# Coarse angles on ScalarE, one mask instruction and a new order of table work in an S4D plus LoRA-FFN kernel

## The chip, the cores and the metric

The kernel runs on one core of a Trainium2 chip, as one program written out by hand for five engines and their queues: TensorE (PE), VectorE (DVE), ScalarE (ACT), GpSimd (POOL) and SyncE (SP, which only issues DMAs here). The metric is the device time of one execution in microseconds (us), lower is better; the median of 3 runs before the change is 204.18 us.

## The reference, cut to what matters

```
# H = 32 heads, N = 64 modes, L = 512, u is x (128, 32, 512), length = itok (128,)
u_m    = u * (arange(L) < length)
A      = -exp(log_A_real) + 1j * A_imag;  dtA = A * exp(log_dt)
K      = 2 * real(sum_n C * (exp(dtA) - 1) / A * exp(dtA * l))        # one kernel row per head
c      = (causal convolution of u_m[h] with K[h], plus u_m * D) * mask
y      = c @ W_base.T + b_base + sum over 4 experts of alpha_e * (c @ A_e.T) @ B_e.T * 2
alpha  = softmax(log(prior) + router logits)                          # over the 4 active experts
out    = x + y
```

The convolution runs over the head axis' inner index; in the kernel the axis named L lies on partitions and the batch of 128 in the free direction, or the reverse after a product.

## The kernel before, in words

**Tables.** The powers of exp(dtA) for lag l = 16a + b are split in a fine part (b, 16 values) and a coarse part (a, 32 values). Each is a decay (`amp`, real powers, built by doubling in `decays` on POOL, L387) times a sine of an angle. An angle is counted in turns, `turn[:, 0]` per fine step and `turn[:, 1]` per coarse step; times the index, plus an offset, less its nearest whole number (rounded by adding and subtracting `MAGIC`), then ACT's Sin. For the fine angles: `fine_turns`, `fine_offset`, `fine_whole`, `fine_rest` (L584 to L594, DVE). For the coarse angles: multiply and add on POOL (L360, L364) or one Identity activation per head on ACT (`coarse_angles`, L445), then `coarse_whole` and `coarse_rest`. Then the coefficient `coef` is multiplied in (`fine_rotate`, `fine_join`) and decays and sines are joined (`fine_side`, `coarse_side`). PE multiplies coarse by fine tables (`k_products`, L820), the result `k_sb` is stored to `kpad` in DRAM and read back in the shape of a Toeplitz block `t_raw`, one load per head.

**Two batches.** `BATCHES` cuts the heads in 0 to 7 (before the first convolution can start) and 8 to 31 ("late", done beside the first steps of the main pipeline, needed from head 8 on). `EARLY` and `MIDDLE` say which late heads' coarse angles ACT makes at which place (8 to 16, 17 to 23); POOL makes 24 to 31.

**Main pipeline.** It has a step per head s, every engine in program order. Values go through PE in pairs: a number is split in a rounded part (`_hi`, ACT) and its rest (`_lo`), and each product is three matmuls (hi hi, hi lo, lo hi). In step s: PE convolves head s (12 matmuls, L866), then does the FFN products of head s-1 in two banks (12 and 12 matmuls, L880), a transpose (L890) and the expert products of head s-2 (L897). DVE adds the residual of head s-3 (`o_sb`, L742), does the softmax pieces of head s-2 (L751 to L763), masks the convolution of head s (L768) and makes `c_lo` (L787); POOL makes `u_lo` and `t_lo` (L380, L384) for the heads from 2 on; ACT rounds and does Exp. Buffers are double: a convolution of head h waits for `c_lo` of head h-2, the first FFN bank of head h for `o_sb` of head h-2. The table work for late heads is hung in steps 0 to 4, at fixed places among the DVE instructions, and its products in step 4 of PE, its output `late_k_out` at the end of step 4 of DVE, its four stores at the end of step 4 of SP.

**Ahead of step 0** DVE makes u_lo of head 0, the rest `w_lo` of the weights (L712, four of 512 columns and a tail, L724), the mask (L715, four instructions, one per block of 128 rows), t_lo of head 0 in two pieces (L717, L720), t_lo of head 1 (L726), and the late fine angles. POOL makes u_lo of head 1, the late decays and eight heads of late coarse angles.

Of the kernel before, what the change touches and what calls it, by code (L numbers as in the profile page):

```python
# [62 lines left out]
def s4d_lora_ffn(nc, u_in, x_in, modes_in, d_in, len_in, act_in, wt_in, bias_in, la_in, lb_in, rw_in,  # L63
# [6 lines left out]
    with ExitStack() as ctx:  # L70
# [236 lines left out]
        def _(pool):  # L307
# [58 lines left out]
            pool.wait_ge(turn16_ready, 1)  # L366
            coarse_turns(hs, done).then_inc(pool_step, 1)
            pool.wait_ge(pool_step, done + 2)
            P_.tensor_scalar(sin_c[:, hs], ang_c[:, hs], MAGIC, 1.0, ALU.add, ALU.mult).then_inc(pool_step, 1)
            pool.wait_ge(pool_step, done + 3)  # L370
            P_.tensor_scalar(sin_c[:, hs], sin_c[:, hs], -MAGIC, 1.0, ALU.add, ALU.mult).then_inc(whole_ready, 1)
            done += 3
# [149 lines left out]
        def _(dve):  # L522
# [199 lines left out]
            t_f = did(fine_offset(late))  # L722
            dve.wait_ge(w_hi_ready, J + 1)
            V.tensor_tensor(w_lo[:, :, L:], pick_a_ps, w_hi[:, :, L:].bitcast(f32), ALU.subtract).then_inc(w_ready, 1)  # L724
            dve.wait_ge(t_hi_ready, 2)
            V.tensor_tensor(t_lo[:, 1], t_raw[:, 1], t_hi[:, 1].bitcast(f32), ALU.subtract).then_inc(t_lo_ready, 1)  # L726
            after(t_f)
            t_f = did(fine_whole(late))
            after(t_f)
# [239 lines left out]
```

## Time and profile before

| | us |
|---|---|
| median of 3 runs (204.09 to 204.19) | 204.18 |
| the profiled execution | 204.0 |
| its span, first to last instruction | 202.2 |
| PE busy in it | 184.8 |
| DVE busy | 122.8 |
| first FFN matmul of head 0 starts | 29.36 |
| first FFN matmul of head 3 starts | 46.13 |

1.8 us of the profiled execution lie outside the span. The page's busy strips show PE at 9 tenths or more from the tenth of 40 slices (45.5 us) to the last but one, and 4 to 9 before; the granted TensorE clock is at full (1.00) in every stretch up to 62 us and 0.99 after it. So the main loop is a PE loop with about 5.3 us a head, and the first 46 us are where other engines are waited for. The names in the rows below are those of the kernel; "x4" behind a row says that it merges four instructions, from the start of the first to the end of the last.

### The profile page before, as it was taken

The numbers are of one execution on the slowest core, as the hardware profiler recorded it, in microseconds if no ns is written. First come the engines' busy times: TensorE is split into PE (matmuls) and PEld (weight loads), VectorE is DVE, ScalarE is ACT, GpSimd is POOL, SyncE is SP. The second block draws the span as 40 slices with busy tenths as digits, with TensorE's granted clock in tenths as the row PEclk, the third lists the DMA queues.
The fourth block names the chain that finished last, engine by engine and source line by source line (L and its number), as shares of the span: only waits on it lengthen the run. The fifth ranks groups of instructions, "written<-read, shape, count | busy, mean of one in ns | idle before, by whom it ended". The sixth has DMA issues, their size and how long they took to land.

```text
span 202.2 us, 4455 instructions
## 1 busy us (share of the span) xinstructions
PE 184.8 (91%) x1346; PEld 175.1 (87%) x1346; DVE 122.8 (61%) x340; ACT 97.6 (48%) x290; POOL 94.9 (47%) x101
## 2 busy tenths in 40 slices
PE   0679469998999999999999999999999999999992
PEld 0377259988999999999999999999999999999991
DVE  4998998985545555555555555555555555555553
ACT  2369477544354444455555445544554444444331
POOL 4856804962455555555555444444444445555000
PEclk9999999999999999999999999999999999999997
DMA  4930753373496756666656666666666575743332
GB/s 110 254 123 12 251 156 107 85 227 107 113 352 192 246 160 212 191 197 188 200 199 205 188 188 194 207 207 207 207 193 219 181 212 181 206 158 104 104 105 107
DMA packets 20949, 35.68 MB, mean 176 GB/s; under 512 B 3482, under 2 KB 4282, under 8 KB 20812
## 3 DMA queue, kind: packets, MB, share of 16 engines
q1 hardware_dynamic: 20940, 35.57, 57.0%
q8 instruction: 4, 0.07, 0.1%
q14 instruction: 5, 0.04, 0.1%
HBM read 27.09 MB, written 8.47 MB: 176 GB/s over the span
## 4 chain that ended last, share of the span: by engine, by line
PE 75%; DVE 19%; issue 2%; ACT 1%; DMA 1%; DVEq 0%
PE ffn_ps L880 44%; PE conv_ps L866 25%; PE ffn_ps L897 4%; DVE w_lo L712 2%; PE zt_ps L890 2%; DVE sin_f L677 1%; DVE conv_ps L768 1%; DVE o_sb L742 1%; DVE amp L686 1%; DMA modes<-modes_in 1%; DVE mask L715 1%; DVE c_lo L787 1%; DVE sin_f L680 1%; DVE ex_q L552 1%; ACT c_hi L510 1%
## 5 line engine op out<-in xcount | busy, mean ns | idle before, releaser
L380 POOL TENSOR_TENSOR u_lo<-u_raw,u_hi 128x512 fp32r<-128x512 f32 x31 | 40.9, 1319 | 85.4 <-ACT u_hi L427 82.3
L880 PE MATMUL ffn_ps<-w_hi,c_hi 128*128 128x292 f32 (+1 forms) x256 | 78.3, 306 | 2.8 <-DVE c_lo L787 1.8
L880 PE MATMUL ffn_ps<-w_hi,c_lo 128*128 128x292 f32 (+1 forms) x256 | 74.0, 289 | 0.0
L880 PE MATMUL ffn_ps<-w_lo,c_hi 128*128 128x292 f32 (+1 forms) x256 | 73.6, 288 | 0.0
L880 PEld LDWEIGHTS ffn_ps<-w_hi,c_hi 128*128 128x128 f32 x256 | 48.2, 188 | 3.4 <-issue 3.2
L880 PEld LDWEIGHTS ffn_ps<-w_lo,c_hi 128*128 128x128 f32 x256 | 48.4, 189 | 0.0
L880 PEld LDWEIGHTS ffn_ps<-w_hi,c_lo 128*128 128x128 f32 x256 | 48.1, 188 | 0.0
L787 DVE TENSOR_TENSOR c_lo<-conv_ps,c_hi 128x512 fp32r<-128x512 f32 x32 | 22.1, 691 | 41.8 <-ACT c_hi L510 41.8
L384 POOL TENSOR_TENSOR t_lo<-t_raw,t_hi 128x512 fp32r<-128x512 f32 x30 | 40.0, 1335 | 0.5 <-ACT t_hi L431 0.5
L501 ACT ACTIVATE z_t<-zt_ps 98x128 fp32r<-98x128 f32 x32 | 8.9, 277 | 42.4 <-PE zt_ps L890 42.4
L866 PE MATMUL conv_ps<-u_hi,t_lo 128*128 128x512 f32 (+1 forms) x124 | 25.0, 323 | 0.0
L866 PE MATMUL conv_ps<-u_lo,t_hi 128*128 128x512 f32 (+1 forms) x124 | 24.9, 322 | 0.0
L866 PE MATMUL conv_ps<-u_hi,t_hi 128*128 128x512 f32 (+1 forms) x124 | 23.4, 311 | 0.0
L742 DVE TENSOR_TENSOR o_sb<-ffn_ps,x_sb 128x512 f32<-128x512 f32 x32 | 22.1, 690 | 1.2 <-PE ffn_ps L897 0.9
L866 PEld LDWEIGHTS conv_ps<-u_hi,t_hi 128*128 128x128 f32 x124 | 21.0, 189 | 1.5
L768 DVE TENSOR_TENSOR conv_ps<-conv_ps,mask 128x512 f32<-128x512 f32 x32 | 22.0, 687 | 0.0
L866 PEld LDWEIGHTS conv_ps<-u_lo,t_hi 128*128 128x128 f32 x124 | 20.6, 189 | 1.4
L866 PEld LDWEIGHTS conv_ps<-u_hi,t_lo 128*128 128x128 f32 x124 | 20.6, 189 | 1.4
L484 ACT ACTIVATE expd<-logit,neg_max 128x4 f32<-128x4 f32 x32 | 9.5, 297 | 24.2 <-DVE neg_max L753 24.1
L431 ACT ACTIVATE t_hi<-t_raw 128x512 fp32r<-128x512 f32 x31 | 19.5, 628 | 2.1 <-DMA t_raw<-kpad 2.1
L510 ACT ACTIVATE c_hi<-conv_ps 128x512 fp32r<-128x512 f32 x32 | 19.0, 592 | 2.6 <-DVE conv_ps L768 2.6
L427 ACT ACTIVATE u_hi<-u_raw 128x512 fp32r<-128x512 f32 x32 | 20.0, 628 | 0.3 <-DMA u_raw<-u_in 0.3
(141 smaller groups left out, 184.9 us busy)
## 6 DMA issues: line engine op xcount, KB each, us to landing
u_raw<-u_in SPq DMA_DIRECT2D x32, 256.0 KB, 3.4
x_sb<-x_in SPq DMA_DIRECT2D x32, 256.0 KB, 3.1
out<-o_sb SPq DMA_DIRECT2D x32, 256.0 KB, 2.1
t_raw<-kpad SPq DMA_DIRECT2D x31, 256.0 KB, 3.7
w_raw<-wt_in SPq DMA_DIRECT2D x1, 1024.0 KB, 6.9
lb<-lb_in SPq DMA_DIRECT2D x1, 256.0 KB
la<-la_in SPq DMA_DIRECT2D x1, 256.0 KB
t_raw<-kpad SPq DMA_DIRECT2D x1, 192.0 KB, 3.5
```

What stands on the lines that cost most here:

```text
L380: P_.tensor_tensor(u_lo[:, p], u_raw[:, p], u_hi[:, p].bitcast(f32), ALU.subtract).then_inc(u_lo_ready, 1)
L384: P_.tensor_tensor(t_lo[:, p], t_raw[:, p], t_hi[:, p].bitcast(f32), ALU.subtract).then_inc(t_lo_ready, 1)
L427: A.activation(u_hi[:, p], u_raw[:, p], ACT.Copy).then_inc(u_hi_ready, 1)
L431: A.activation(t_hi[:, p], t_raw[:, p], ACT.Copy).then_inc(t_hi_ready, 1)
L484: nc.scalar.activation(expd[:, p], logit[:, p], ACT.Exp, bias=neg_max[:, p], accum_out=exp_sum[:, p]).then_inc(exp_ready, 1)
L501: nc.scalar.activation(z_t[0:LORA_K, p], zt_ps[0:LORA_K, 0:P], ACT.Copy).then_inc(zt_ready, 1)
L510: nc.scalar.activation(c_hi[:, p], conv_ps[:, p], ACT.Copy).then_inc(c_hi_ready, 1)
L742: V.tensor_tensor(o_sb[:, q].rearrange("p (a n) -> p a n", a=2), ffn_ps[:, q, :, 0:HALF], x_sb[:, q].rearrange("p (a n) -> p a n", a=2), A ...
L768: V.tensor_tensor(conv_ps[:, p], conv_ps[:, p], mask[:, :, :].rearrange("p j b -> p (j b)"), ALU.mult).then_inc(c_ready, 1)
L787: V.tensor_tensor(c_lo[:, p], conv_ps[:, p], c_hi[:, p].bitcast(f32), ALU.subtract).then_inc(c_lo_ready, 1)
L866: mm = nc.tensor.matmul(conv_ps[:, p, d * P:], t[:, p, d * P:(d + 1) * P], u[:, p, 0:L - d * P], start=(n == 0 and d == 0), stop=(n == 2 a ...
L880: mm = nc.tensor.matmul(ffn_ps[:, p, bank, 0:cols.stop - cols.start], cc[:, p, j * P:(j + 1) * P], w[:, j, cols], start=(n == 0 and j == 0 ...
```

## The change

It has seven parts, each short.

1. Coarse angles of heads 0 to 7: made by ACT with eight Identity activations ahead of the first sines, no longer by four POOL instructions; the rounding (`coarse_whole`, which POOL did in two) becomes a DVE instruction, behind `prod[:, 1]`; `coarse_rest` moves back behind `tmp[6]`.
2. Coarse angles of late heads: `MIDDLE` goes from 24 to 19, `EARLY` goes. ACT makes 8 to 18 in one piece ahead of the first `t_hi`, POOL makes 19 to 31, ahead of the late decays.
3. POOL's late decays wait for t_lo of head 0 (`t_lo_ready` 1).
4. DVE ahead of step 0: the `w_lo` tail moves up, the mask is one instruction over 512 columns, `fine_offset` and `fine_whole` move ahead of the second piece of t_lo of head 0.
5. t_lo of head 1 moves from ahead of step 0 into step 0, between mask and c_lo of head 0.
6. `coarse_whole` moves behind c_lo of head 0, `coarse_rest` ahead of c_lo of head 1, `coarse_side` from the end of step 3 into step 4 between mask and `c_lo`; the two `lora_b` instructions move one place back (the second into step 2, behind `z_rows`).
7. The late products on PE move to the end of step 4, `late_k_out` into step 5 ahead of `c_lo`, the four stores on SP into step 5, ahead of the store of `out`.

```diff
@@ POOL
-            pool.wait_ge(turn16_ready, 1)
-            coarse_turns(hs, done).then_inc(pool_step, 1)
...
-            P_.tensor_scalar(sin_c[:, hs], ang_c[:, hs], MAGIC, 1.0, ALU.add, ALU.mult).then_inc(pool_step, 1)
...
-            P_.tensor_scalar(sin_c[:, hs], sin_c[:, hs], -MAGIC, 1.0, ALU.add, ALU.mult).then_inc(whole_ready, 1)
...
             split_u(1, 1)
+            coarse_turns(slice(MIDDLE, H), done).then_inc(late_coarse_ready, 1)
+            done += 1
+            pool.wait_ge(t_lo_ready, 1)
             done = decays(*BATCHES[1], done)
-            coarse_turns(slice(MIDDLE, H), done).then_inc(late_coarse_ready, 1)
             pool.wait_ge(t_lo_ready, 2)
@@ ACT
+            act.wait_ge(turn16_ready, 1)
+            coarse_angles(*BATCHES[0])
             fine_sines(0)
             coarse_sines(0)
...
-            act.wait_ge(turn16_ready, 1)
-            coarse_angles(BATCHES[1][0], EARLY)
+            coarse_angles(BATCHES[1][0], MIDDLE)
             act.wait_ge(first_block_loaded, 16)
...
-            coarse_angles(EARLY, MIDDLE)
@@ DVE, mask
-            for j in range(J):
-                V.tensor_scalar(mask[:, j], len_i[:, :], const[:, C_STEP + j:C_STEP + j + 1], None, ALU.is_gt).then_inc(mask_ready, 1)
+            V.tensor_tensor(mask[:, :, :], len_i[:, :].rearrange("p (o b) -> p o b", o=1).broadcast_to([P, J, B]),
+                            const[:, C_STEP:C_STEP + J].rearrange("p (j o) -> p j o", o=1).broadcast_to([P, J, B]),
+                            ALU.is_gt).then_inc(mask_ready, 1)
@@ DVE, steps
+                if not inner and s == 2:
+                    b_rows = slice(LORA_K - 2, LORA_K)
...
                     if not inner and s == 0:
-                        dve.wait_ge(coarse_ready, MIDDLE - BATCHES[1][0])
-                        dve.wait_ge(late_coarse_ready, 1)
-                        table_step[0] = did(coarse_whole(late))
+                        dve.wait_ge(t_hi_ready, 2)
+                        V.tensor_tensor(t_lo[:, 1], t_raw[:, 1], t_hi[:, 1].bitcast(f32), ALU.subtract).then_inc(t_lo_ready, 1)
                     if not inner and s == 1:
...
+                        after(table_step[0])
+                        coarse_rest(late).then_inc(ang_ready, 1)
...
+                    if not inner and s == 4:
+                        dve.wait_ge(sin_ready, 4)
+                        coarse_side(late).then_inc(table_ready, 1)
+                    if not inner and s == 5:
+                        late_k_out()
...
-                if not inner and s == 3:
-                    dve.wait_ge(sin_ready, 4)
-                    coarse_side(late).then_inc(table_ready, 1)
-                if not inner and s == 4:
-                    late_k_out()
@@ PE
-                if not inner and s == 4:
-                    pe.wait_ge(table_ready, 4)
-                    k_products(late_k_ps, 2, G)
...
                 step(s, s % 2, False)
+                if s == 4:
+                    pe.wait_ge(table_ready, 4)
+                    k_products(late_k_ps, 2, G)
```

On POOL, behind the first decays: `amp` is the table of powers, `ang_c` the coarse angles of late heads. Before:

```order
L380 TENSOR_TENSOR u_lo<-u_raw,u_hi 128x512 [waits u_hi_ready,u_lo_ready]
L393 TENSOR_TENSOR amp<-amp 128x2x24
L393 TENSOR_TENSOR amp<-amp 128x2x24x2 [waits pool_step]
L393 TENSOR_TENSOR amp<-amp 128x2x24x4 [waits pool_step]
L393 TENSOR_TENSOR amp<-amp 128x2x24x8 [waits pool_step]
L393 TENSOR_TENSOR amp<-amp 128x24x15 [waits pool_step]
L360 TENSOR_TENSOR ang_c<-turn,const 128x256 [waits pool_step]
L364 TENSOR_SCALAR ang_c<-ang_c,const 128x256 [waits pool_step]
```

and now:

```order
L374 TENSOR_TENSOR u_lo<-u_raw,u_hi 128x512 [waits u_hi_ready,u_lo_ready]
L360 TENSOR_TENSOR ang_c<-turn,const 128x416
L364 TENSOR_SCALAR ang_c<-ang_c,const 128x416 [waits pool_step]
L387 TENSOR_TENSOR amp<-amp 128x2x24 [waits t_lo_ready]
L387 TENSOR_TENSOR amp<-amp 128x2x24x2 [waits pool_step]
L387 TENSOR_TENSOR amp<-amp 128x2x24x4 [waits pool_step]
L387 TENSOR_TENSOR amp<-amp 128x2x24x8 [waits pool_step]
L387 TENSOR_TENSOR amp<-amp 128x24x15 [waits pool_step]
```

The angles, 1.6 times as wide, now stand ahead of the powers, and the powers behind a wait for DVE.

On DVE, from the `w_lo` instructions to the first two `c_lo`, before:

```order
L715 TENSOR_SCALAR mask<-len_i,const 128x128 [waits len_loaded]
L715 TENSOR_SCALAR mask<-len_i,const 128x128 x3
L717 TENSOR_TENSOR t_lo<-t_raw,t_hi 128x128 [waits first_block_hi]
L585 TENSOR_TENSOR ang_f<-turn,const 128x384
L720 TENSOR_TENSOR t_lo<-t_raw,t_hi 128x384 [waits t_hi_ready]
L588 TENSOR_SCALAR ang_f<-ang_f 128x384 [waits dve_step]
L724 TENSOR_TENSOR w_lo<-ffn_ps,w_hi 128x4x36 [waits w_hi_ready]
L726 TENSOR_TENSOR t_lo<-t_raw,t_hi 128x512 [waits t_hi_ready]
L591 TENSOR_SCALAR sin_f<-ang_f 128x2x384 [waits dve_step]
L594 TENSOR_TENSOR ang_f<-ang_f,sin_f 128x2x384 [waits dve_step]
L768 TENSOR_TENSOR conv_ps<-conv_ps,mask 128x512 [waits conv_done,bias_ready,mask_ready]
L579 TENSOR_SCALAR sin_c<-ang_c 128x768 [waits late_coarse_ready,coarse_ready]
```

and now:

```order
L712 TENSOR_TENSOR w_lo<-ffn_ps,w_hi 128x4x36 [waits w_hi_ready]
L714 TENSOR_TENSOR mask<-len_i,const 128x512 [waits len_loaded]
L581 TENSOR_TENSOR ang_f<-turn,const 128x384
L719 TENSOR_TENSOR t_lo<-t_raw,t_hi 128x128 [waits first_block_hi]
L584 TENSOR_SCALAR ang_f<-ang_f 128x384 [waits dve_step]
L587 TENSOR_SCALAR sin_f<-ang_f 128x2x384 [waits dve_step]
L725 TENSOR_TENSOR t_lo<-t_raw,t_hi 128x384 [waits t_hi_ready]
L590 TENSOR_TENSOR ang_f<-ang_f,sin_f 128x2x384 [waits dve_step]
L769 TENSOR_TENSOR conv_ps<-conv_ps,mask 128x512 [waits conv_done,bias_ready,mask_ready]
L773 TENSOR_TENSOR t_lo<-t_raw,t_hi 128x512 [waits t_hi_ready]
L790 TENSOR_TENSOR c_lo<-conv_ps,c_hi 128x512 [waits c_hi_ready]
L575 TENSOR_SCALAR sin_c<-ang_c 128x768 [waits late_coarse_ready,coarse_ready]
```

Between the second piece of t_lo of head 0 and the first mask multiplication (L768, now L769) stood five instructions, and one stands there now.

## Rows read from the trace of the kernel before

**Rows 1.** The page, part 1: busy us, share of the span, instructions.

```profile
PE 184.8 (91%) x1346; PEld 175.1 (87%) x1346; DVE 122.8 (61%) x340; ACT 97.6 (48%) x290; POOL 94.9 (47%) x101
```

**Rows 2.** Chain that ended last, in order of time: start us, us, what.

```profile
27.16 0.70 DVE conv_ps L768
...
43.31 2.07 DVE amp L686
45.38 0.61 DVE o_sb L742
46.13 1.86 PE ffn_ps L880 x12
47.99 0.53 PE pick_ps L820 x43
```

**Rows 3.** Timeline of DVE, 8 to 15 us: start us, us, instruction.

```profile
8.19 0.22 DVE L631 SCALAR_TENSOR_TENSOR ex_q<-ex_q,ex_r 128x64 f32<-128x64 f32 x1
...
8.54 0.64 DVE L635 SCALAR_TENSOR_TENSOR ex_q<-ex_q,ex_r 128x64 f32<-128x64 f32 x1
...
9.91 0.39 DVE L644 TENSOR_SCALAR ex_bits<-ex_k 128x64 int32<-128x64 f32 x1
...
14.64 0.42 DVE L686 TENSOR_TENSOR amp<-amp,sin_c 128x256 f32<-128x256 f32 x1
```

**Rows 4.** Timeline of POOL, 8 to 10 us.

```profile
8.34 0.75 POOL L360 TENSOR_TENSOR ang_c<-turn,const 128x256 f32<-128x256 f32 x1 [0.38 <-DVE turn L629]
```

**Rows 5.** Timeline of ACT, 17 to 22 us.

```profile
17.15 2.85 ACT L445 ACTIVATE ang_c<-const,turn 128x32 f32<-128x32 f32 x9
21.19 0.31 ACT L463 ACTIVATE t_hi<-t_raw 128x128 fp32r<-128x128 f32 x1 [1.19 <-DMA t_raw<-kpad]
```

**Rows 6.** Timeline of DVE and POOL, narrow windows from 16.5 to 25 us.

```profile
16.79 0.68 DVE L712 TENSOR_TENSOR w_lo<-w_raw,w_hi 128x512 fp32r<-128x512 f32 x1
16.88 1.73 POOL L380 TENSOR_TENSOR u_lo<-u_raw,u_hi 128x512 fp32r<-128x512 f32 x1 [3.09 <-DVE u_lo L706]
...
16.79 2.37 DVE L712 TENSOR_TENSOR w_lo<-w_raw,w_hi 128x512 fp32r<-128x512 f32 x2
...
18.57 4.42 POOL L393 TENSOR_TENSOR amp<-amp 128x48 f32<-128x48 f32 x5
...
20.51 1.79 DVE L715 TENSOR_SCALAR mask<-len_i,const 128x128 f32<-128x128 int32 x4
...
22.23 0.91 DVE L717 TENSOR_TENSOR t_lo<-t_raw,t_hi 128x128 fp32r<-128x128 f32 x1
...
23.95 0.55 DVE L720 TENSOR_TENSOR t_lo<-t_raw,t_hi 128x384 fp32r<-128x384 f32 x1
...
25.70 0.55 DVE L591 TENSOR_SCALAR sin_f<-ang_f 128x768 f32<-128x768 f32 x1
```

**Rows 7.** Timeline of ACT, DVE and POOL, 29 to 39 us.

```profile
29.13 0.95 DVE L582 TENSOR_TENSOR ang_c<-ang_c,sin_c 128x768 f32<-128x768 f32 x1
...
32.07 1.28 ACT L484 ACT_TABLE_LOAD   x1
...
35.34 2.09 DVE L677 TENSOR_TENSOR sin_f<-sin_f,coef 128x768 f32<-128x768 f32 x1
...
36.57 2.02 POOL L384 TENSOR_TENSOR t_lo<-t_raw,t_hi 128x512 fp32r<-128x512 f32 x1
...
38.92 0.68 DVE L742 TENSOR_TENSOR o_sb<-ffn_ps,x_sb 128x512 f32<-128x512 f32 x1
```

**Rows 8.** Timeline of PE, 25 to 33 us.

```profile
25.36 0.27 PE L853 MATMUL conv_ps<-u_hi,t_lo 128*128 128x128 f32 x1
...
29.36 0.37 PE L880 MATMUL ffn_ps<-w_hi,c_hi 128*128 128x292 f32 x1 [1.82 <-DVE c_lo L787]
...
32.45 0.75 PE L866 MATMUL conv_ps<-u_hi,t_hi 128*128 128x512 f32 x4
```

**Rows 9.** Timeline of SP's queue, 50 to 53 us.

```profile
50.49 1.82 SPq L269 DMA_DIRECT2D kpad<-k_sb  x4
```

More of the change, by code:

```diff
@@ L20 @@
 BATCHES = ((0, 8), (8, H))
-EARLY, MIDDLE = 17, 24
+MIDDLE = 19
 ET, E, R = 16, 4, 8
@@ L364, in coarse_turns @@
                 return P_.tensor_scalar(ang_c[:, hs], ang_c[:, hs], const[:, C_OFF:C_OFF + 1], 1.0, ALU.add, ALU.mult)
[L366 to L372 removed]
             pool.wait_ge(inv_a2_ready, 1)
+            pool.wait_ge(pool_step, done)
             P_.tensor_tensor(gain[:, :, :], gain[:, :, :],
@@ L665, in _ @@
             t_p = did(V.tensor_tensor(prod[:, 1], gain[:, 1:3], pair(tmp[5]), ALU.mult))
+            dve.wait_ge(coarse_ready, BATCHES[0][1])
+            t_c = did(coarse_whole(hs))
             after(t_e)
             t_n = did(V.tensor_tensor(tmp[6][:, :], cos_less_one, em1[:, :], ALU.add))
+            after(t_c)
+            coarse_rest(hs).then_inc(ang_ready, 1)
             after(t_n)
@@ L712, in _ @@
                 V.tensor_tensor(w_lo[:, j, 0:L], w_raw[:, j], w_hi[:, j, 0:L].bitcast(f32), ALU.subtract).then_inc(w_ready, 1)
+            dve.wait_ge(w_hi_ready, J + 1)
+            V.tensor_tensor(w_lo[:, :, L:], pick_a_ps, w_hi[:, :, L:].bitcast(f32), ALU.subtract).then_inc(w_ready, 1)
             dve.wait_ge(len_loaded, 16)
-            for j in range(J):
-                V.tensor_scalar(mask[:, j], len_i[:, :], const[:, C_STEP + j:C_STEP + j + 1], None, ALU.is_gt).then_inc(mask_ready, 1)
+            V.tensor_tensor(mask[:, :, :], len_i[:, :].rearrange("p (o b) -> p o b", o=1).broadcast_to([P, J, B]),
+                            const[:, C_STEP:C_STEP + J].rearrange("p (j o) -> p j o", o=1).broadcast_to([P, J, B]),
+                            ALU.is_gt).then_inc(mask_ready, 1)
+            t_f = did(fine_turns(late))
             dve.wait_ge(first_block_hi, 1)
             V.tensor_tensor(t_lo[:, 0, 0:P], t_raw[:, 0, 0:P], t_hi[:, 0, 0:P].bitcast(f32), ALU.subtract).then_inc(first_block_lo, 1)
-            t_f = did(fine_turns(late))
+            after(t_f)
+            t_f = did(fine_offset(late))
+            after(t_f)
+            t_f = did(fine_whole(late))
             dve.wait_ge(t_hi_ready, 1)
@@ L721, in _ @@
             after(t_f)
[L722 to L729, printed above, removed]
             fine_rest(late).then_inc(ang_ready, 1)
-            dve.wait_ge(mask_ready, J)
+            dve.wait_ge(mask_ready, 1)
             dve.wait_ge(bias_ready, 1)
@@ L765, in step @@
                     residual(s - 3)
+                if not inner and s == 2:
+                    b_rows = slice(LORA_K - 2, LORA_K)
+                    V.scalar_tensor_tensor(lora_b[b_rows, :], lora_b[b_rows, :].bitcast(f32), const[b_rows, C_LAST:C_LAST + 1],
+                                           b_raw[b_rows, :], ALU.mult, ALU.add).then_inc(lora_b_ready, 1)
                 if here(s, inner):
@@ L785, in step @@
                         fine_side(late).then_inc(table_ready, 1)
+                    if not inner and s == 4:
+                        dve.wait_ge(sin_ready, 4)
+                        coarse_side(late).then_inc(table_ready, 1)
+                    if not inner and s == 5:
+                        late_k_out()
                     dve.wait_ge(c_hi_ready, s + 1)
@@ L788, in step @@
                 if not inner and s == 0:
-                    after(table_step[0])
-                    coarse_rest(late).then_inc(ang_ready, 1)
+                    dve.wait_ge(coarse_ready, MIDDLE)
+                    dve.wait_ge(late_coarse_ready, 1)
+                    table_step[0] = did(coarse_whole(late))
                 if not inner and s == 1:
-                    b_rows = slice(LORA_K - 2, LORA_K)
-                    V.scalar_tensor_tensor(lora_b[b_rows, :], lora_b[b_rows, :].bitcast(f32), const[b_rows, C_LAST:C_LAST + 1],
-                                           b_raw[b_rows, :], ALU.mult, ALU.add).then_inc(lora_b_ready, 1)
+                    dve.wait_ge(lora_b_hi, 2)
+                    lo_rows = slice(2 * E * R, 3 * E * R)
+                    V.scalar_tensor_tensor(lora_b[lo_rows, :], pick_ps[lo_rows, :], SCALING, lora_b[lo_rows, :].bitcast(f32),
+                                           ALU.mult, ALU.subtract).then_inc(lora_b_ready, 1)
                 if not inner and s == 2:
@@ L906, in step @@
                     ffn(s - 1, q, 1, range(J), inner)
-                if not inner and s == 4:
-                    pe.wait_ge(table_ready, 4)
-                    k_products(late_k_ps, 2, G)
                 if here(s - 2, inner):
```

10 lines of the change are left out of this document (2 added, 8 removed).

## The prediction

> **What bounds the kernel now.** I read the page first: PE is busy 91% of the span, DVE 61% [rows 1]. The chain in order of time shows where DVE is what the rest waits for: but for the last residual, ahead of 46.13 us, where the first FFN bank of head 3 starts [rows 2]. From there PE follows PE with about 5.3 us a head to the end. So the change can only move the start of that run. Everything below asks one thing: how much earlier than 46.13 does that bank start? Each microsecond there is one at the end (the profiled run is 204.0 us, its span 202.2, the median 204.18; I subtract from the median).
>
> Ahead of 46.13 PE waits in three places. It waits for the first Toeplitz block and its t_lo (DVE's L717 at 22.23, L720 at 23.95 [rows 6]); between the last matmul of head 0's convolution, which ends at 25.63, and the first FFN matmul at 29.36 [rows 8], since DVE comes to the mask multiplication only at 27.16 [rows 2]; and it waits 0.8 us up to 46.13, for the residual of head 1 (0.61), which stood behind `coarse_side` (2.07) [rows 2]. The timelines of DVE and POOL show a fourth thing, which decides how much can be won: they hinder each other. The second `w_lo` ended at 19.16 (16.79 + 2.37), while the first took 0.68 alone; POOL's u_lo began at 16.88, took 1.73 and ended at 18.61, so the second w_lo did its 0.55 only behind it [rows 6]. In the same way L635 took 0.64 beside a POOL instruction of 0.75 [rows 3, 4], where its like, L631, took 0.22 [rows 3]; and `fine_rotate` took 2.09, of which POOL's u_lo held it off for 1.2, while POOL's t_lo behind it took 2.02 [rows 7]. Instructions that read or write PSUM, as L742 with 0.68 [rows 7], don't show it. I treat it as a turn taken: a DVE instruction with two SBUF inputs, or the short ones of the front, waits for the POOL instruction that runs, and the other way round.
>
> The Trainium skill, "GPSIMD Engine Reference", section 1 Specifications, says the same of the SBUF interfaces: shared with VectorE, with contention for DVE instructions in a 2-port mode or with two SBUF inputs. It speaks against part 2 of the change, which puts POOL's widened angles beside `w_lo`; were the rule not to hold there, the sum would be that of the second case below.
>
> **The change part by part.**
>
> Part 1, the front. Four POOL instructions go from 8.34 to 10.9. What DVE lost to them: L635 0.42, L644 0.19 (0.39 against the 0.20 of its kind), and 0.2 each on L591 and L648, which ran beside POOL in the same way; about 1.0 us [rows 3, 4]. What DVE gets: one rounding of 256 columns, 0.28 by scaling the 0.55 of 768 columns [rows 6], up to 0.45 if it meets the first decays; and these, being 1 us earlier too, still cover the products. The last of the front, `fine_rotate`, then escapes the last of them (0.2). ACT's eight Identities: 9 took 2.85, so 0.31 apart and 2.5 for eight [rows 5]; from 8.3 to 10.85. The rounding wants them at about 11.15, so they just fit; if ACT were 0.3 later, the front would lose that. Sum: -1.0 + 0.35 - 0.2 = -0.85; bounds -0.3 (the rounding at 0.45, ACT late by 0.3, nothing at rotate) and -1.1 (nothing but the 1.0 lost, with ACT's Identities no further apart). `coarse_side`, which ended at 15.06 [rows 3], ends at 14.2. Everything on k_sb, its store and reload follows: the first block is rounded at 20.35 instead of 21.19 [rows 5]. ACT's eleven late angles, 3.5 us from 16.95, end at 20.4, so they cost nothing; a larger gain at the front would meet them.
>
> Parts 2 and 4, DVE up to t_lo of head 0. `w_lo` starts at 15.94 (16.79 - 0.85). By turns: first to 16.6; POOL's u_lo to 17.75; second to 18.3; POOL's multiplication of 416 columns, between the 0.75 of 256 [rows 4] and 1.2, taken as 0.95, to 19.25; third to 19.8; POOL's add 0 to 0.5, taken as 0.3; fourth to 20.65. That is no earlier than the present 20.59: the gain of the front is eaten, because two long POOL instructions take the place of short ones. From there POOL is silent, as the decays wait (part 3). Tail 0.22; mask one instruction of 512 columns at the 0.62 of a `w_lo` without its overlap, where four took 1.79 in turns with the decays [rows 6]; fine turns 0.47; first t_lo 0.25 in place of 0.91 [rows 6]; offset 0.32; rounding 0.48; second t_lo 0.55 [rows 6]. Start of the first t_lo 21.9 instead of 22.23; end of the second 23.5 instead of 24.50. So -1.0 here, bounds -0.4 (POOL's add held in full and 1.2 for the multiplication) and -1.9 (no turns at all; then the second block's t_hi, 22.84 - 0.85, binds). PE ends the convolution of head 0 at 24.65 instead of 25.63 [rows 8].
>
> Part 5, step 0. `fine_rest` (0.86) ends at 24.3, ahead of the convolution, so the mask starts when PE is done, at 24.75 instead of 27.16 [rows 2]. Behind it t_lo of head 1, which PE now waits for with its last four matmuls of head 1: 25.35 to about 25.95, with the decays' third instruction in between. c_hi ends at 26.1, c_lo at 26.8, and FFN of head 0 starts at 26.95 instead of 29.36 [rows 8]: -2.4. If t_lo meets the 0.9 us instruction of the decays instead, -1.7. The convolution of head 1 is done by then; its four matmuls need 0.65 behind t_lo.
>
> Part 3 and 6, steps 0 to 2. The late decays (4.42 in turns [rows 6], about 3.2 alone) start at 23.6 and end near 28.2. Queued behind them on POOL are u_lo and t_lo of head 2, for which PE waits in step 2. DVE: `coarse_whole` to 27.3, mask of head 1 to 27.9, `coarse_rest` from 28.15 to 29.0 (it took 0.95 from 29.13 [rows 7]), so the late sine and the Exp table load (1.28) start at 29.95 instead of 32.07 [rows 7]. POOL: u_lo of head 2 to 30.15, t_lo to 31.4. PE: 3.09 behind 26.95 (29.36 to 32.45 [rows 8]) is 30.05, its t_lo is asked for at 31.3; a stall of 0.1 to 0.2. From table load to `fine_rotate` it was 3.27 [rows 7]; now the second `lora_b`, which used to lie in the table load's shadow, stands in that stretch: +0.6. So rotate starts at 33.8 instead of 35.34; it meets POOL's u_lo of head 3, is done at 35.25, and the residual of head 0 starts at 36.8 by a pass with clean turns, 37.9 where rotate and join each meet a full POOL instruction. I take 37.0 instead of 38.92 [rows 7]: -1.9. PE alone would want it at 36.4, so about 0.6 to 1 us of the -2.4 is given back on DVE here. x_sb and the loads of t of heads 2 to 4 are asked for 1 us or more after landing and hide.
>
> Part 6, step 4. From the residual of head 0 the old pattern repeats to the residual of head 1, but `coarse_side` is gone from in front of it (2.07 [rows 2]). The residual of head 1 is then 1 us early, PE's convolution of head 4 is what is late, and the bank of head 3 starts without its stall: 0.9 more. `coarse_side` in step 4 lies between the mask (44.2) and a c_lo that waits for ACT's c_hi until 46: at 0.85 alone or 2.07 in turns it is hidden there; without that cover it would cost its length. Its table is wanted by PE at 46.8, 1.5 us later.
>
> Part 7. PE's 0.53 [rows 2] stay, only later; DVE's `late_k_out` (0.25) lies in the wait for c_hi. SP now blocks in step 5 on k_sb until about 50.2 and issues four stores in 1.82 [rows 9], about as early as now (50.49), but with the loads of head 7 ahead of them. Queued behind are the store of head 2, the load of x for head 4 and u and t of head 8. These are wanted at about 57.5, and land near 56.5 and 58.3; the last may hold ACT by 0.1 us, as the load of head 7 does now. Nothing counted.
>
> Sum at the bank of head 3: 46.13 - 1.9 - 0.9 = 43.3, -2.8 us. 204.18 - 2.8 = 201.4.
>
> **The rivals.**
>
> Light turns (chance 0.15): POOL's angles beside `w_lo` cost nothing and DVE is 0.6 us earlier at t_lo. For it: short POOL instructions sometimes let DVE pass twice. Against it: the 2.37 of two `w_lo`. PE then binds from FFN of head 0 (26.4): 26.4 + 3.09 + two steps of 5.3 + 1.87 = 42.0 to 42.8; 200.8.
>
> Heavy turns (0.22): decays, u_lo and t_lo of head 2 pile up with t_lo of head 1, `coarse_rest` and rotate. For it: seven DVE instructions of this kind now lie beside POOL work, 0.3 to 1.2 us each. The residual of head 0 only 0.8 earlier, the stall of head 3 gone: -1.7; 202.5.
>
> Front lost (0.06): the rounding waits for ACT and meets decays, and DVE is no earlier at `w_lo`; -0.85 of the sum goes; 202.2.
>
> The stall stays (0.04): something else than `coarse_side` keeps PE at the bank of head 3, so only the shift of 1.9 minus a new wait remains; 203.3.
>
> Slower (0.04): the late decays, now held back by t_lo of head 0, delay POOL's u_lo and t_lo of head 2, and PE's convolution of head 2. It decides where the decays end later than about 31.5 (t_lo of head 2 would then come at 34.2, 2.8 later than counted). 4.42 in turns from 23.6 says 28; twice their length, 32.4, would give t_lo at 35.1 and 205.1. Against it: POOL's own work in them is 3.2.
>
> **How the numbers follow.** Forecast as summed (201.0 to 201.9) 0.49; the others as given. The bounds of the parts reach -1.5 to -3.4. The range 200.7 to 202.7 leaves out the lower tail of the light case, the top of the heavy one, and the last two: about 2 in 10. A measurement can tell 0.2% (0.4 us) from no change. Slower 0.04; within 0.2% 0.03 (between the stalled and the slower case); faster 0.93.
>
> **What would show it.** In the profile after: `coarse_side` of the first batch ends at 14.2; the second `w_lo` again ends about 1.7 us behind the first and the fourth near 20.6; one mask instruction of 0.6 to 0.7; t_lo of head 0 ends at 23.5; FFN of head 0 starts at 27.0; the residual of head 0 at 37.0; no idle time of PE ahead of the bank of head 3, at 43.3; a 5.3 us step from then on. It would be wrong where `fine_rotate` or `coarse_rest` take over 2 us, or where PE waits for POOL in step 2 by more than 0.5 us.

## The result, and the profile after

The changed kernel takes 202.55 us in the median of 20 runs (200.71 to 203.89), the kernel before 204.39 us (204.09 to 205.1) beside it: a ratio of 0.991, 95% interval 0.989 to 0.993, a gain of 1.8 us. The 201.4 us of the forecast is 1.15 us below the median, which lies inside its range. The changed kernel's times are not one cluster: three of the 20 lie at 200.7 to 200.9, eight at 202.1 to 202.6, nine at 203.2 to 203.9. The kernel before spreads less: 18 of its 20 runs lie at 204.1 to 204.6, two at 205.0 and 205.1. The profiled execution of the changed kernel is one of the three (200.71 us, span 198.9, against 204.0 and 202.2 before), so it shows the change at its best, 3.3 us.

Its page, part 1 and the slices of PE and of TensorE's granted clock (answering to [rows 1]):

```profile
PE 185.6 (93%) x1346; PEld 175.7 (88%) x1346; DVE 118.8 (60%) x338; ACT 98.6 (50%) x293; POOL 94.0 (47%) x97
...
PE   0599699999999999999999999999999999999992
...
PEclk9999999999999999999999999999999999999999
```

The timeline of DVE in the same run, front to step 4 (start us, us, instruction; line numbers have moved by a few):

```profile
13.96 0.42 DVE L684 TENSOR_TENSOR amp<-amp,sin_c 128x256 f32<-128x256 f32 x1
15.39 0.19 DVE L702 TENSOR_TENSOR k_sb<-ffn_ps,d_lag 128x32 f32<-128x32 f32 x1 [1.02 <-PE ffn_ps L820]
...
16.17 4.27 DVE L710 TENSOR_TENSOR w_lo<-w_raw,w_hi 128x512 fp32r<-128x512 f32 x4
...
20.58 0.80 DVE L714 TENSOR_TENSOR mask<-len_i,const 128x512 f32<-128x512 int32 x1
21.30 0.55 DVE L581 TENSOR_TENSOR ang_f<-turn,const 128x384 f32<-128x384 f32 x1
21.77 0.28 DVE L719 TENSOR_TENSOR t_lo<-t_raw,t_hi 128x128 fp32r<-128x128 f32 x1
21.97 0.35 DVE L584 TENSOR_SCALAR ang_f<-ang_f 128x384 f32<-128x384 f32 x1
22.35 0.56 DVE L587 TENSOR_SCALAR sin_f<-ang_f 128x768 f32<-128x768 f32 x1
22.82 0.55 DVE L725 TENSOR_TENSOR t_lo<-t_raw,t_hi 128x384 fp32r<-128x384 f32 x1
...
24.65 0.70 DVE L769 TENSOR_TENSOR conv_ps<-conv_ps,mask 128x512 f32<-128x512 f32 x1 [0.41 <-PE conv_ps L853]
25.26 0.76 DVE L773 TENSOR_TENSOR t_lo<-t_raw,t_hi 128x512 fp32r<-128x512 f32 x1
...
27.71 0.99 DVE L578 TENSOR_TENSOR ang_c<-ang_c,sin_c 128x768 f32<-128x768 f32 x1
...
33.80 1.20 DVE L675 TENSOR_TENSOR sin_f<-sin_f,coef 128x768 f32<-128x768 f32 x1
...
36.49 0.68 DVE L739 TENSOR_TENSOR o_sb<-ffn_ps,x_sb 128x512 f32<-128x512 f32 x1
...
43.98 0.94 DVE L684 TENSOR_TENSOR amp<-amp,sin_c 128x768 f32<-128x768 f32 x1
```

Of POOL, the late powers, which now wait until t_lo of head 0 is done:

```profile
23.46 4.42 POOL L387 TENSOR_TENSOR amp<-amp 128x48 f32<-128x48 f32 x5 [2.62 <-DVE t_lo L725]
```

And of PE (the first FFN matmul of head 0 and of head 3), answering to [rows 2, 8]:

```profile
26.85 0.37 PE L880 MATMUL ffn_ps<-w_hi,c_hi 128*128 128x292 f32 x1
...
42.79 0.35 PE L880 MATMUL ffn_ps<-w_hi,c_hi 128*128 128x292 f32 x1
```

Set against the rows of before: the mask multiplication of head 0 starts at 24.65 instead of 27.16 [rows 2], and DVE now waits for PE there (0.41), not PE for DVE; FFN of head 0 at 26.85 instead of 29.36 [rows 8]; the residual of head 0 at 36.49 instead of 38.92 [rows 7]; the bank of head 3, with no wait in its row, at 42.79 instead of 46.13 [rows 2], 3.34 earlier. From there the two runs are alike. `coarse_side` of the late heads takes 0.94, free of POOL, where it took 2.07 [rows 2].

So in this execution the new order of work gives 3.3 us, and 17 of the 20 runs get less. The question for the experiments was what these 17 lose.

### The profile page after: what moved, and what is told of

The parts are those of the page before. It is cut to its first block, busy times and chain, and to the rows that moved or that the text cites. A ratio compares the mean times of both kernels' runs of the same rounds, so it can differ in the third digit from the quotient of the medians.

```text
span 198.9 us, 4453 instructions
## 1 busy us (share of the span) xinstructions
PE 185.6 (93%) x1346; PEld 175.7 (88%) x1346; DVE 118.8 (60%) x338; ACT 98.6 (50%) x293; POOL 94.0 (47%) x97
## 4 chain that ended last, share of the span: by engine, by line
PE 85%; DVE 11%; DMA 1%; issue 1%; ACT 0%; DVEq 0%
PE ffn_ps L880 50%; PE conv_ps L866 29%; PE ffn_ps L897 4%; DVE w_lo L710 2%; PE zt_ps L890 2%; DMA modes<-modes_in 1%; DVE ex_q L548 1%; DVE o_sb L739 1%; PE conv_ps L853 1%; DVE sin_f L587 0%; DVE mask L714 0%; DVE conv_ps L769 0%; DVE t_lo L773 0%; DVE ang_f L581 0%; DVE u_lo L704 0%
## 5 line engine op out<-in xcount | busy, mean ns | idle before, releaser
L374 POOL TENSOR_TENSOR u_lo<-u_raw,u_hi 128x512 fp32r<-128x512 f32 x31 | 41.8, 1347 | 79.6 <-ACT u_hi L423 76.2
L378 POOL TENSOR_TENSOR t_lo<-t_raw,t_hi 128x512 fp32r<-128x512 f32 x30 | 39.5, 1315 | 0.0
L769 DVE TENSOR_TENSOR conv_ps<-conv_ps,mask 128x512 f32<-128x512 f32 x32 | 22.0, 687 | 0.8 <-PE conv_ps L853 0.4
```

The lines of the kernel that those rows point to most:

```text
L374: P_.tensor_tensor(u_lo[:, p], u_raw[:, p], u_hi[:, p].bitcast(f32), ALU.subtract).then_inc(u_lo_ready, 1)
L378: P_.tensor_tensor(t_lo[:, p], t_raw[:, p], t_hi[:, p].bitcast(f32), ALU.subtract).then_inc(t_lo_ready, 1)
L769: V.tensor_tensor(conv_ps[:, p], conv_ps[:, p], mask[:, :, :].rearrange("p j b -> p (j b)"), ALU.mult).then_inc(c_ready, 1)
```

## The experiments

Each run also lists the mean granted clock of TensorE. In the changed kernel's 20 runs time and clock go together: 0.998 to 1.0 at 200.7 to 200.9 us, 0.985 to 0.992 at 202.1 to 202.6, 0.977 to 0.981 at 203.2 to 203.9. Ahead of head 0's first matmul the kernel runs `WARM_UP` = 12 dummy matmuls (L838), whose result nobody uses. The first experiments ask whether their number decides in which group a run falls.

**The changed kernel again (e1).** No edit.

> The changed kernel, unchanged. Its 20 runs spread from 200.71 to 203.89 us, and mean granted clock and time go together (0.998 with 200.7, 0.990 with 202.3, 0.979 with 203.6). Theory (clock): the dummy matmuls now end at 20.3 us of the span, and the sparse matmuls of head 0 behind them leave PE idle in pieces; in most executions the clock falls back to its lower level somewhere from 20 to 32 us, while the instruction order ahead of it is as in the profile. So: most runs 202 to 203.9, and a profile at a mean clock under 0.995 shows the low stretch there, not in the main loop. Rival (load): the clock is lowered in the main loop, by PE being busier; then the low stretch lies past 50 us. Rival (clock counts nothing): the spread has another cause, DMA or turns at the shared interface, and runs of equal clock differ by 2 us.

Six runs from 200.60 to 202.54 us, three at 200.6 to 200.8 with clocks of 0.998 and 0.999, three at 202.0 to 202.5 with 0.988 to 0.991: half of them, where most were expected above 202. The profile fell on one of the first three, so it doesn't show where a slower run loses time; e12 does.

**16 dummy matmuls (e2).**

```diff
-WARM_UP = 12
+WARM_UP = 16
```

> The changed kernel with 16 dummy matmuls instead of 12 ahead of head 0. Theory (clock): PE stays active to about 21.5 us, which delays the first real matmul by 0.5 us at most but it had to wait for t_lo anyway; the clock doesn't fall, all runs lie at 200.7 to 201.0, faster than the changed kernel by 1.5 us in the median and than the kernel before by 3.3. Rival (load): no change of the spread, median 202.5.

Six runs from 200.60 to 201.08 us, median 200.83, ratio to before 0.982 (0.980 to 0.985). No run is in the upper groups, 21 of 27 runs with 12 are. Its trace is that of the changed kernel up to hundredths: FFN of head 0 at 26.83, bank of head 3 at 42.75. The 16 runs of e7 to e10 below, which all have 16 dummies and the new order of POOL's work, don't spread either: 0.2 to 0.4 us within each kernel. So the dummies alone settle the spread, and the load in the main loop, which is the same, is ruled out as its cause.

**`coarse_side` back in step 3 (e3), and the same with 16 dummies (e7).**

```diff
                 if not inner and s == 2:
                     after(table_step[0])
                     table_step[0] = did(fine_join(late))
+                if not inner and s == 3:
+                    dve.wait_ge(sin_ready, 4)
+                    coarse_side(late).then_inc(table_ready, 1)
...
-                    if not inner and s == 4:
-                        dve.wait_ge(sin_ready, 4)
-                        coarse_side(late).then_inc(table_ready, 1)
```

> The changed kernel with coarse_side of the late heads back at the end of step 3, ahead of the residual of head 1. Theory: in the profile PE again waits before the first bank of head 3, by 2.07 less the 1.3 us of lead that the residual of head 1 now has (41.6 against 43.0 us), 0.7 to 0.9 us; median of equal clock +0.8. Rival: the residual is early enough to hide it, no wait and no change.

> The changed kernel with 16 dummy matmuls and coarse_side of the late heads back at the end of step 3. Theory: +0.8 to +0.9 us on 200.8, the wait of PE ahead of head 3's first bank (0.77 us in the profile of the same edit with 12).

e3 has the same three groups (201.6 to 202.1, 203.5 to 203.6, 204.2 to 204.7), each about 1 us above those of the changed kernel. e7 is free of them: 201.65 to 201.88, median 201.79, +0.96 on e2. Timelines of DVE and PE in e7:

```profile
40.82 2.06 DVE L684 TENSOR_TENSOR amp<-amp,sin_c 128x768 f32<-128x768 f32 x1
42.80 0.68 DVE L739 TENSOR_TENSOR o_sb<-ffn_ps,x_sb 128x512 f32<-128x512 f32 x1
...
43.63 0.37 PE L880 MATMUL ffn_ps<-w_hi,c_hi 128*128 128x292 f32 x1 [0.76 <-DVE o_sb L739]
```

The bank of head 3 starts 0.88 later than in e2 (43.63 against 42.75), behind the same wait as before the change [rows 2]. The new place of `coarse_side` is worth 0.9 to 1.0 us.

**The kernel before with 10 dummies (e4) and with 16 (e6).** Only `WARM_UP` differs.

> The kernel before with 10 dummy matmuls instead of 12: they end at 19.4 us instead of 20.1, so PE is idle 0.8 us longer ahead of head 0, as in the changed kernel. Theory (clock): its runs spread too, from 204.1 up to 206 or 207, with mean clocks from 0.994 down to 0.975. Rival (load): 204.1 to 205, as with 12.

> The kernel before with 16 dummy matmuls. Theory (clock): mean clocks of 0.99 and more in all runs, but the time as before, 204.0 to 204.4, since the low stretch was hidden behind DVE. The change itself, at 16 dummy matmuls on both sides, is then worth 3.3 us. Rival: 16 dummy matmuls are worth some of the 1.6 us by themselves, so this kernel gets to 203.

e4: 12 runs, 203.98 to 205.06, median 204.17, no change (ratio 0.999, 0.997 to 1.001), with clocks from 0.978 to 1.0. The expected spread of time did not come; that of the clock did. The profile says why, in PE's granted clock by stretch (columns: stretch, length, busy us of PE, PEld, DVE, ACT, POOL with their counts, clock, share of the DMA engines, GB/s):

```profile
22.00:25.00 3.00, 2.74 (x6) 1.50 (x6) 3.00 (x7) 1.88 (x5) 2.56 (x3) 0.50 0.85 313
25.00:28.00 3.00, 3.00 (x13) 2.81 (x13) 2.97 (x6) 1.54 (x6) 0.00 (x0) 0.50 0.67 222
28.00:29.00 1.00, 1.00 (x7) 0.96 (x6) 0.80 (x2) 1.00 (x2) 0.00 (x0) 0.76 0.33 127
```

The clock is at 0.5 (1.2 GHz) from about 21.7 to 28.5 us, the convolutions of heads 0 and 1 take up all of that time, and FFN of head 0 still starts at 29.33, where it started at 29.36 at full clock [rows 8]: DVE sets that time with its mask and c_lo, and the slow matmuls only fill the 1.82 us for which PE had waited there.

The kernel before with its 12 dummies has such clocks too, though none of its slower runs was profiled. Of the 55 runs of it that were timed beside e1 to e12, 30 list a mean of 0.977 to 0.981. Of these, 19 took 203.8 to 204.5 us, no more than the 25 runs at higher clocks (up to 204.6), but the other 11 took 204.7 to 205.5. So the low stretch was there before the change, hidden in most runs, and in a fifth of them it came with some 0.9 us.

e6 went against its expectation: 10 runs, median 205.32, ratio 1.003 (1.000 to 1.006). Four of them lie at 204.2 to 204.3, as fast as before, one at 204.9 and five at 205.8 to 206.0. In its profile (205.86 us) the clock is at full until 29 us and falls only then, and there it is not hidden:

```profile
29.58 0.56 PE L880 MATMUL ffn_ps<-w_hi,c_hi 128*128 128x292 f32 x1 [1.83 <-DVE c_lo L787]
29.93 0.45 PE L880 MATMUL ffn_ps<-w_lo,c_hi 128*128 128x292 f32 x1
30.18 0.45 PE L880 MATMUL ffn_ps<-w_hi,c_lo 128*128 128x292 f32 x1
```

The 1.83 us that PE idled for c_lo stand ahead of it; the FFN matmuls follow each other at 0.25 us, where the changed kernel's profile has 0.13 (27.06 to 27.19), until about 32.7. So more dummies are no cure by themselves. In this profile they carried the clock over the first thin stretch of PE's work, and it fell at a second one right behind it, the wait for c_lo. The changed kernel has no such wait in its profile (26.85, no wait in the row).

**8 dummies in the changed kernel (e5).**

> The changed kernel with 8 dummy matmuls, so that PE is idle some 1.5 us longer ahead of head 0. Theory (clock): the granted clock stays or falls low over the matmuls of heads 0 and 1 in nearly every run and in the profile (a stretch at 0.5 between 20 and 30 us), and since DVE is now done with head 0 early, PE itself is late there: the first FFN matmul of head 0 starts at 28 to 29.5 us instead of 26.8, all runs at 202 to 204. With 10 dummy matmuls in the kernel before, the same low stretch (21.4 to 28.2 us) cost nothing, as PE waited for DVE's mask. Rival: a low clock costs no more here than there; runs at 200.7.

10 runs, 201.99 to 203.75, median 202.36; FFN of head 0 at 28.06 against 26.83. No run is below 201.9, as expected: seven lie at 202.0 to 202.4, three at 203.5 to 203.8. The profile holds a surprise: it lists a mean clock of 1.000 for 202.41 us. Three PE rows of it:

```profile
21.15 0.76 PE L853 MATMUL conv_ps<-u_hi,t_hi 128*128 128x512 f32 x1 [2.45 <-ACT t_hi L460]
...
25.23 1.38 PE L866 MATMUL conv_ps<-u_hi,t_hi 128*128 128x512 f32 x4
...
27.41 0.81 PE L866 MATMUL conv_ps<-u_hi,t_lo 128*128 128x512 f32 x4
```

Four matmuls of head 1 take 1.38 us where the same four took 0.75 in another head [rows 8], and 0.81 from 27.4 on. The 8 dummies are slow too (3.78 us, where the 16 of e6 take 5.63), so in this run the clock had not risen before head 0. The Trainium skill, "TensorE: Matmul & The Clock Gate", part 1, What's actually happening, says that the throttled state is the default and that activity releases it; the trace agrees, by these matmul times.

**The front on POOL again (e8),** on top of 16 dummies: part 1 undone.

```diff
+            pool.wait_ge(turn16_ready, 1)
+            coarse_turns(hs, done).then_inc(pool_step, 1)
+            pool.wait_ge(pool_step, done + 2)
+            P_.tensor_scalar(sin_c[:, hs], ang_c[:, hs], MAGIC, 1.0, ALU.add, ALU.mult).then_inc(pool_step, 1)
...
-            coarse_angles(*BATCHES[0])
             fine_sines(0)
```

> The changed kernel with 16 dummy matmuls and the coarse angles of heads 0 to 7 back on POOL with their rounding (part 1 undone). Theory: coarse_side of the first batch ends at 15.1 instead of 14.4, 0.7 later, and the front's chain, store and w_lo follow by 0.5 to 0.7; w_lo and the rest are DVE's, so t_lo of head 0 ends 0.5 to 0.7 later, and so the end: +0.6. Rival (turns at the shared interface leave the front no effect on the end): +0.1 or less.

201.30 to 201.57, median 201.38: +0.55. Against e2 `coarse_side` of the first batch ends at 15.03 instead of 14.35, w_lo starts at 16.76 instead of 16.15, FFN of head 0 at 27.45 instead of 26.83.

**More late angles on ACT (e9),** on top of 16 dummies: ACT makes nine more heads in its idle pieces, POOL four instead of 13.

```diff
-MIDDLE = 19
+MIDDLE = 28
...
-            coarse_angles(BATCHES[1][0], MIDDLE)
+            coarse_angles(BATCHES[1][0], 19)
             act.wait_ge(first_block_loaded, 16)
             A.activation(t_hi[:, 0, 0:P], t_raw[:, 0, 0:P], ACT.Copy).then_inc(first_block_hi, 1)
+            coarse_angles(19, 21)
             act.wait_ge(t_loaded[0], 16)
             A.activation(t_hi[:, 0, P:], t_raw[:, 0, P:], ACT.Copy).then_inc(t_hi_ready, 1)
+            coarse_angles(21, 25)
             split_t(1, 1, 16)
+            coarse_angles(25, MIDDLE)
```

> The changed kernel with 16 dummy matmuls and nine more of the late heads' coarse angles made by ACT (19 and 20 behind the first rounded block, 21 to 24 behind the second piece, 25 to 27 behind head 1's), so POOL makes four heads instead of 13 beside w_lo. Theory (turns): w_lo's four take 3.3 to 3.6 us instead of 4.27, t_lo of head 0 ends 0.4 to 0.7 earlier (then t_hi of its second piece, 22.2, binds) and with PE following PE from the first FFN on, the end too: 200.2 to 200.5. Rival: the ACT instructions between the rounded blocks delay them, no gain or +0.2.

Four runs, 200.01 to 200.38, median 200.20, ratio to before 0.980 (0.976 to 0.984): the fastest kernel of this study, 0.6 us below e2 and 4.0 below the kernel before. The timeline of DVE in it:

```profile
16.06 3.78 DVE L713 TENSOR_TENSOR w_lo<-w_raw,w_hi 128x512 fp32r<-128x512 f32 x4
...
19.98 0.68 DVE L717 TENSOR_TENSOR mask<-len_i,const 128x512 f32<-128x512 int32 x1
...
22.19 0.56 DVE L728 TENSOR_TENSOR t_lo<-t_raw,t_hi 128x384 fp32r<-128x384 f32 x1
```

The w_lo group loses 0.5 us of turns (3.78 against 4.27), the mask 0.12, and the second t_lo now starts when its t_hi is ready (ACT rounds it from 21.64 to 22.16).

**t_lo of head 1 ahead of step 0 again (e10),** on top of 16 dummies: part 5 undone.

```diff
             fine_rest(late).then_inc(ang_ready, 1)
+            dve.wait_ge(t_hi_ready, 2)
+            V.tensor_tensor(t_lo[:, 1], t_raw[:, 1], t_hi[:, 1].bitcast(f32), ALU.subtract).then_inc(t_lo_ready, 1)
```

> The changed kernel with 16 dummy matmuls and t_lo of head 1 back ahead of step 0 (part 5 undone), between the late fine angles and the mask of head 0. Theory: fine_rest ends at 24.2, t_lo of head 1 then runs to 25.0 to 25.2, the mask starts there instead of 24.63 and c_lo follows 0.4 to 0.5 later; PE's last products of head 1 no longer wait: the first FFN +0.4, the end +0.3 to +0.5. Rival: turns with the late decays there cost 1 us or more.

Neither the expectation nor its rival came: 200.70 to 200.99, median 200.85 against 200.83. FFN of head 0 starts only 0.16 later (26.99), and the residual of head 0 0.14 later (36.61 against 36.47). Either place costs about the same: ahead of step 0 the instruction runs mostly in DVE's wait for PE and delays the mask by 0.17 (24.80 against 24.63), in step 0 PE waits 0.25 for it. Part 5 is worth nothing that can be measured.

**POOL's late work in its old order (e11),** on top of 16 dummies: part 3 undone, and with it the order of part 2, as the angles go back behind the powers. The run can't tell the wait from the order.

```diff
-            coarse_turns(slice(MIDDLE, H), done).then_inc(late_coarse_ready, 1)
-            done += 1
-            pool.wait_ge(t_lo_ready, 1)
             done = decays(*BATCHES[1], done)
+            coarse_turns(slice(MIDDLE, H), done).then_inc(late_coarse_ready, 1)
```

> The changed kernel with 16 dummy matmuls and POOL's late work in its old order: powers at once behind u_lo of head 1, the 13 heads of angles behind them, no wait for t_lo. Theory (turns): w_lo's four in about 3.7 us instead of 4.27, but mask, late fine angles and t_lo of head 0 take turns with powers and angles, so t_lo of head 0 ends 0.3 to 0.8 later; t_lo of head 1 and step 1 run free of turns and give 0.2 back; the end +0.2 to +0.6. Rival (turns cost the same wherever they lie): no change.

203.27 to 205.58, median 203.81: +3.0, as slow as the kernel before (ratio 0.999, 0.996 to 1.003), where +0.2 to +0.6 was expected. Its timeline of DVE:

```profile
20.98 1.23 DVE L579 TENSOR_TENSOR ang_f<-turn,const 128x384 f32<-128x384 f32 x1
22.13 0.92 DVE L717 TENSOR_TENSOR t_lo<-t_raw,t_hi 128x128 fp32r<-128x128 f32 x1
22.97 1.04 DVE L582 TENSOR_SCALAR ang_f<-ang_f 128x384 f32<-128x384 f32 x1
24.04 0.87 DVE L585 TENSOR_SCALAR sin_f<-ang_f 128x768 f32<-128x768 f32 x1
24.84 0.54 DVE L723 TENSOR_TENSOR t_lo<-t_raw,t_hi 128x384 fp32r<-128x384 f32 x1
```

and of POOL:

```profile
18.06 4.84 POOL L387 TENSOR_TENSOR amp<-amp 128x48 f32<-128x48 f32 x5
```

Against the changed kernel's 0.55, 0.28, 0.35 and 0.56 the first four take 2.3 us more; with w_lo 0.5 faster, t_lo of head 0 ends 2.0 later (25.38). POOL works beside them until 24.5: the powers to 22.9, then the angles. The third microsecond is the clock: the mask of head 0 is 2.03 later than in e2 (26.66 against 24.63), FFN of head 0 3.0 (29.83 against 26.83). In between, PE does the products of head 1 at the lower level: PE had idled 1.3 and 1.5 us for the two t_lo, and the profile shows that level for 3.4 us from about 26.4 on. The 16 dummies don't prevent it here, and three of the ten runs, at 205.4 to 205.6, lose more.

**The changed kernel a third time, for a profile (e12).** No edit, one run.

> The changed kernel, unchanged, for a profile. Theory (clock): with a time of 202 us or more, PE's matmuls of head 0 or 1, or the first FFN, are twice as far apart as in the profile of 200.7 us, and DVE's instructions up to the mask of head 0 are where they were; with 200.6 to 200.9 the trace is as before.

203.64 us, mean clock 0.980, and with it the missing picture. Stretches of it, then of the profile of 200.71 us, columns as above:

```profile
23.00:24.00 1.00, 0.52 (x3) 0.50 (x3) 1.00 (x2) 0.63 (x1) 0.47 (x1) 0.62 0.97 373
24.00:27.00 3.00, 3.00 (x13) 2.81 (x13) 1.82 (x4) 0.77 (x2) 2.69 (x5) 0.50 0.62 194
27.00:30.00 3.00, 3.00 (x13) 2.90 (x12) 2.24 (x5) 1.95 (x4) 2.52 (x3) 0.50 0.30 90
```

```profile
24.00:27.00 3.00, 2.74 (x18) 2.40 (x18) 2.60 (x5) 1.85 (x4) 2.69 (x5) 1.00 0.60 198
27.00:30.00 3.00, 3.00 (x25) 3.00 (x26) 2.97 (x5) 2.64 (x5) 3.00 (x3) 1.00 0.29 101
```

In the same 6 us PE did 26 matmuls instead of 43. Then DVE, POOL and PE of e12:

```profile
22.89 0.55 DVE L725 TENSOR_TENSOR t_lo<-t_raw,t_hi 128x384 fp32r<-128x384 f32 x1
...
25.50 0.70 DVE L769 TENSOR_TENSOR conv_ps<-conv_ps,mask 128x512 f32<-128x512 f32 x1 [1.18 <-PE conv_ps L853]
...
29.53 2.02 DVE L578 TENSOR_TENSOR ang_c<-ang_c,sin_c 128x768 f32<-128x768 f32 x1
```

```profile
29.46 1.28 POOL L378 TENSOR_TENSOR t_lo<-t_raw,t_hi 128x512 fp32r<-128x512 f32 x1
```

```profile
28.68 0.55 PE L880 MATMUL ffn_ps<-w_hi,c_hi 128*128 128x292 f32 x1
...
45.64 0.35 PE L880 MATMUL ffn_ps<-w_hi,c_hi 128*128 128x292 f32 x1
```

Up to t_lo of head 0 DVE is within 0.07 us of the other trace. Then it waits for PE (1.18 instead of 0.41), the mask is 0.85 late, FFN of head 0 1.83 late, and `coarse_rest`, shifted by that, now meets POOL's t_lo of head 2 in full (2.02 instead of 0.99), which takes it to 2.85 late; the bank of head 3 starts at 45.64 instead of 42.79. That 2.85 us is nearly all of the run's 2.93.

This is the slowest of the three groups. No profile fell on the middle one (202.0 to 202.6), so what it loses stays open. The profile of e5 (202.41 us) has such a time: FFN of head 0 1.23 late against e2, `coarse_rest` 1.53, and the bank of head 3 at 44.44, 1.69 late.

## Why the prediction was right, and where it missed

**At full clock the path of DVE held, and with it the turns taken with POOL.** Forecast, and the profile of the fastest group: `coarse_side` of the first batch ends at 14.2, measured 14.38; fourth w_lo 20.65, measured 20.44; first t_lo starts 21.9, measured 21.77; second ends 23.5, measured 23.37; mask 24.75, measured 24.65; FFN of head 0 26.95, measured 26.85; residual of head 0 37.0, measured 36.49; bank of head 3 43.3, measured 42.79. The two differences of 0.5 at the end come from `fine_rotate`. It starts at 33.80 as forecast, takes 1.20 and not 1.45, and the 0.2 that the forecast added to its pass with clean turns (36.8) wasn't needed.

In e11 the first t_lo, with two SBUF inputs, takes 0.92 beside POOL where it takes 0.28 without; the add and the rounding, with one input, take 0.69 and 0.31 more. The Trainium skill, "GPSIMD Engine Reference", section 1 Specifications, names contention on the SBUF interfaces for DVE instructions with two SBUF inputs or in a 2-port mode. The trace agrees for the two inputs; in which mode the other two ran, no row shows. If that rule had not held beside `w_lo`, the sum would have been that of the light turns (200.8), the first of the rivals, and not the "second case" to which the prediction points.

**The step that failed is the one that isn't in the sum.** The clock was read as "at full (1.00) in every stretch up to 62 us" from one profile, and the sum prices every PE matmul at the upper level, in all executions. The mask was to start "when PE is done, at 24.75", and with that PE's own speed became what counts, at the very place where its work is thin: dummies done at 20.3, then five matmuls until 23.4 with waits between. In e12 the clock falls there, and 21 of 27 runs with 12 dummies are 1.4 to 3.3 us above the best run, at mean clocks to match. Before the change a fall there cost nothing in the profile of e4, and up to some 1 us in a fifth of the runs. The term is 0 in the best runs and 1.7 in the median (202.55 less 200.83 of e2); the sum for a run at full clock should have been -3.3, not -2.8 (the bank of head 3 goes from 46.13 to 42.79), and the median moved by -1.8. The two errors partly cancel, which is why 201.4 looks closer than the steps behind it were.

**The prediction's own signs say the same.** It would be wrong, it said, where `coarse_rest` takes over 2 us; in e12 it takes 2.02, moved onto POOL's t_lo by the clock. And that the median of 202.55 meets the 202.5 of the heavy turns is chance: that rival has turns pile up at full clock, and in the profile at full clock `coarse_rest` and rotate took 0.99 and 1.20. In the same way the fastest group meets the 200.8 of the light turns, though `w_lo` did take its turns (4.27 for four) and t_lo of head 0 was not 0.6 early but 0.1.

**Part 1** was to bring 0.85 at the front; e8 shows 0.68 at `coarse_side` and 0.55 at the end. Against e8 `k_sb` starts only 0.26 earlier in e2 (15.37), after a wait of 1.02 for PE's products where e8 waits 0.61; DVE's next instruction gains 0.60. What holds these products back when they start earlier stays open.

**Parts 2 and 3** were treated as a price to pay ("the gain of the front is eaten"). Half of that holds: w_lo got no earlier, and e9 won 0.6 back by taking POOL's angles away. The other half was undervalued: POOL's new order with the wait of the powers behind t_lo, which I listed as the danger of the slower rival, is the largest single part. Without it the kernel is as slow as before (e11). The late powers ended at 27.9, near the 28 of the text, and PE shows no wait for POOL in step 2.

**Part 5** was given a part in the 2.4 us of step 0; e10 shows none. With t_lo of head 1 put back the mask is 0.17 later; the rest of its 2.5 us comes from the other instructions that no longer stand, or stand shorter and earlier, ahead of it. **Part 6**: 0.9 forecast for the stall, 0.96 measured (e7); `coarse_side` at its new place is hidden, as said. **Part 4's** single mask instruction and **part 7** were not tried alone.

The parts undone one at a time (0.55, 0.96, 0.0, 3.0) add to 4.5, more than the 3.5 between e2 and the kernel before, though part 4 is not among them: they are prices at this order of work and don't add.

## What to carry to other kernels

When a change lets TensorE follow its inputs more closely at the start, read PE's matmul spacing there in several executions, not one: work that was hidden behind another engine is now timed at whatever clock the chip grants in that run. Four more dummy matmuls removed 1.7 us from the median here, and added 1.0 to it in the kernel before, where a second thin stretch follows; check both sides. And look for waits that keep GpSimd silent while VectorE does its critical two-input work: here POOL's new order, with 2.6 us of idle time ahead of its powers, was worth more (3.0) than any other part tried alone.

## What the runs showed of the hardware that was not expected

The granted clock fell to half (1.2 GHz) for some 6.8 us after PE had run dummies for 5.3 us and then only five matmuls in 3 us (e12). The profile of another execution of the same kernel has the same work there and stays at full. A mean clock near 1 doesn't say that PE was at speed: e5 lists 1.000 with matmuls at half speed up to about 27 us. And where two engines take turns, a shift can grow: in e12 a delay of 1.83 us became 2.85, because one DVE instruction of 0.99 fell on a POOL instruction of 1.28 and took 2.02.
